# Preparing the experts' first weights in the convolution, and adding the second bias in the tail

**Profiler page.** How to read it: one execution, slowest core, us unless ns; L and a number is a source line. 1 busy time by engine, 2 the same in 40 slices (tenths; PEclk the granted TensorE clock), 3 DMA queues, 4 the chain that set the end, 5 groups by cost and what they waited for, 6 DMA issues and landing times.

```text
span 288.6 us, 5833 instructions
## 1 busy us (share of the span) xinstructions
PE 220.9 (77%) x1877; PEld 174.1 (60%) x1877; DVE 187.1 (65%) x541; ACT 109.0 (38%) x242; POOL 138.8 (48%) x173
## 2 busy tenths in 40 slices
PE   0659999699999895974927497965999689699242
PEld 0335979699999895852504021324999688699220
DVE  3999999793376877698072548122897677677132
ACT  2454080003200224277253461203776567567100
POOL 2499400854976000017755536010488776677531
PEclk9959999989999997898685555555899999999855
DMA  6800350300000080001110101371666667662193
GB/s 191 319 0 1 129 254 8 140 0 3 0 3 0 3 291 14 2 0 55 47 48 28 46 18 57 89 244 35 201 215 219 212 206 247 202 227 94 45 320 112
DMA packets 21692, 31.23 MB, mean 108 GB/s; under 512 B 3336, under 2 KB 13968, under 8 KB 21264
## 3 DMA queue, kind: packets, MB, share of 16 engines
q1 hardware_dynamic: 17136, 24.08, 24.9%
q0 software_dynamic: 2272, 4.69, 4.9%
q10 hardware_dynamic: 2256, 2.10, 2.2%
HBM read 14.90 MB, written 6.73 MB: 75 GB/s over the span
## 4 chain that ended last, share of the span: by engine, by line
PE 55%; DVE 14%; SPq 9%; DMA 7%; issue 7%; ACT 3%; POOL 1%; ACTq 1%; POOLq 0%
PE ps L1062 19%; PE ps L1015 6%; PE ps L1205 5%; SPq L396 4%; PE ps L1032 4%; SPq L371 3%; PE ps L1215 3%; PE ps L1089 2%; SPq L394 2%; PE ps L1207 2%; DMA ar_qf<-rank_rows 2%; DMA ar_t<-expert_rows 2%; PE ps L1295 2%; PE ps L1115 2%; DMA ar_ln<-in_x_tok 1%
## 5 line engine op out<-in xcount | busy, mean ns | idle before, releaser
L329 POOL TENSOR_TENSOR ar_t<-bandf,pwt 128x640 f32<-128x640 f32 (+1 forms) x48 | 50.5, 1091 | 37.9 <-PE ps L1062 29.0
L439 POOL DMA_INDIRECT expert_rows<-ar_t,rt x32 | 31.1, 971 | 57.6 <-ACT ar_t L584 49.1
L1062 PEld LDWEIGHTS ps<-ar_x,ar_t 128*128 128x128 f32 x480 | 55.1, 193 | 1.2 <-issue 1.2
L1062 PE MATMUL ps<-ar_x,ar_t 128*128 128x128 f32 (+2 forms) x480 | 55.7, 276 | 0.0
L452 POOL DMA_INDIRECT rank_rows<-ar_t x39 | 38.5, 987 | 27.2 <-ACT ar_t L477 17.2
L1015 PE MATMUL ps<-ar_ln 128*128 128x128 f16 x468 | 34.4, 226 | 0.3 <-DVE ar_ln L968 0.3
L1015 PEld LDWEIGHTS ps<-ar_ln 128*128 128x128 f16 x468 | 31.1, 102 | 1.1 <-DVE ar_ln L968 0.7
L477 ACT ACTIVATE ar_kv<-ps 128x512 f32<-128x512 f32 x16 | 8.7, 597 | 54.7 <-PE ps L1077 45.7
L976 DVE SCALAR_TENSOR_TENSOR ar_t<-ar_t 128x512 f16<-128x512 f32 x39 | 27.0, 693 | 1.3
L477 ACT ACTIVATE ar_t<-ps 128x512 f32<-128x512 f32 x39 | 23.3, 597 | 9.9 <-PE ps L1015 9.5
L1295 PE MATMUL ps<-w2p,ar_t 128*128 x312 | 26.1, 221 | 0.0
(11 more groups left out here) (143 smaller groups left out, 374.2 us busy)
## 6 DMA issues: line engine op xcount, KB each, us to landing
ar_ln<-w1p SPq DMA_DIRECT2D x39, 256.0 KB
ar_t<-expert_rows SPq DMA_DIRECT2D x39, 65.0 KB
w2raw<-in_w SPq DMA_DIRECT2D x1, 2048.0 KB, 8.4
ar_kv<-in_w SPq DMA_DIRECT2D x1, 2048.0 KB, 8.1
bandf<-in_band SPq DMA_DIRECT2D x3, 640.0 KB, 7.3
ar_ln<-in_x_tok SPq DMA_DIRECT2D x4, 256.0 KB, 4.2
ar_u<-in_x_ch ACTq DMA_DIRECT2D x1, 1024.0 KB, 4.9
ar_qf<-rank_rows SPq DMA_DIRECT2D x4, 256.0 KB, 4.9
```

The costliest lines, as they stand in the source:

```text
L329: ins = engine.tensor_tensor(out[:, o, g0:g1], band, w.unsqueeze(2).unsqueeze(3).broadcast_to(shape), ALU.mult)
L439: pool.indirect_dma_start(rows_d, bass.IndirectOffsetOnAxis(ap=posu[:, r * NT + t:r * NT + t + 1], axis=0), rr[r][:, t, :], None).then_inc ...
L1062: ins = mm_(out[:, :, y0:y1], th[h % 2][:, at:at + P], xpv[ty][:, :, g, y0 + dy:y1 + dy], start=dy == 2, stop=dy == 1)
```

**Old kernel.**

| | before |
|---|---|
| median of 3 runs | 292.88 us |
| the profiled execution's own time | 290.42 us |
| its span in the profile | 288.6 us |
| TensorE matmul busy | 220.9 us (77%) |
| VectorE busy | 187.1 us (65%) |
| ScalarE busy | 109.0 us (38%) |
| GpSimd busy | 138.8 us (48%) |
| the chain that ended last: TensorE, VectorE | 55%, 14% of the span |

**Reference program.**

```python
x = x + conv_ref(_ln_c(x), w_qkv, w_dw, w_pw, w_proj, bn...)
t = _to_tokens(x)
t = t + ffn_ref(_ln_t(t), W_g, w1, b1, w2, b2)

def conv_ref(x, ...):
    qkv = _conv(x, w_qkv)
    agg = _conv(_conv(qkv, w_dw, groups=C3), w_pw, groups=3 * DIM)
    qkv = jnp.concatenate([qkv, agg], axis=1)
    q, k, v = split(qkv)
    vk = jnp.einsum('bhds,bhes->bhde', v_with_ones, relu(k))
    out = jnp.einsum('bhde,bhes->bhds', vk, relu(q))
    ...
def ffn_ref(x, W_g, w1, b1, w2, b2):     # B, S, H, E, K = 8, 512, 128, 8, 2
    probs = softmax(jnp.einsum('bsh,he->bse', x, W_g))
    top_w, top_idx = jax.lax.top_k(probs, K)
    h = gelu(jnp.einsum('bsh,ehf->bsef', x, w1) + b1)
    expert_out = jnp.einsum('bsef,efh->bseh', h, w2) + b2
    return sum over the 2 chosen experts of top_w * expert_out
```

**Change tried.** Row 0 of `w1` is now given as an array of its own, spread over all partitions by a transfer into the buffer of `qf[1]` (with zeros in partition 0), and subtracted by GpSimd between and after the last Toeplitz builds. The bias `b1` takes the place of row 0 in the array that is loaded. `w1` is loaded in two halves over the raw `w2`, so the splitting of both into float16 parts lies in the convolution. `b2` by the gates is a product at the end that starts the banks to which the results are then transposed. The value-key products of the first branch are split round Toeplitz group 4, and those of the second come after group 10. GpSimd waits for the second normalisation of VectorE before it builds the first matrix.

```diff
@@ sync
-            sp.wait_ge(s_aex, 8)
-            sp.dma_start(w1raw, w1_d).then_inc(s_w1raw, 16)
+            sp.wait_ge(s_fw, 2 * CH)
+            sp.wait_ge(s_kv0t, 2 * CH)
+            for i in range(2):
+                if i:
+                    sp.wait_ge(s_w1s, E // 2)
+                sp.dma_start(row0, w1r_d[0:1, i * NTOK:(i + 1) * NTOK].broadcast_to([P, NTOK])).then_inc(s_row, 16)
+                sp.wait_ge(s_row, 32 * i + 16)
+                zeros = pad_d[0:NT, 0:C].rearrange("t c -> () t c")
+                sp.dma_start(row0[0:1, :].rearrange("p (t c) -> p t c", c=C), zeros).then_inc(s_row, 16)
+                sp.wait_ge(s_wl, (i + 1) * E // 2)
+                a = slice(i * E // 2 * F, (i + 1) * E // 2 * F)
+                sp.dma_start(wraw[:, a], w1_d[:, a]).then_inc(s_w1raw[i], 16)
             sp.wait_ge(s_tz, 12)
-            sp.dma_start(b1raw, b1_d).then_inc(s_b1raw, 16)
-            sp.dma_start(frow, frow_d).then_inc(s_b1raw, 16)
@@ gpsimd
+            def w1_less_row(k):
+
+                pool.wait_ge(s_row, 32 * (2 * k // E + 1))
+                pool.wait_ge(s_w1raw[2 * k // E], 16)
+                a = slice(k * F, (k + 1) * F)
+                nc.gpsimd.tensor_tensor(wraw[:, a], wraw[:, a], row0[:, k % 4 * F:(k % 4 + 1) * F], ALU.subtract).then_inc(s_w1s, 1)
+
+            pool.wait_ge(s_xn[0], 2)
             toeplitz(0, 0, GG // 4)
             toeplitz(0, GG // 4, GG // 2)
             toeplitz(1)
             toeplitz(3)
             toeplitz(4)
+            for k in range(E // 2):
+                w1_less_row(k)
             toeplitz(5)
+            for k in range(E // 2, E):
+                w1_less_row(k)
@@ scalar
+            for k in range(E):
+                w2_hi(k)
             kv1_out(0)
             for k in range(E // 2):
-                w2_hi(k)
+                w1_hi(k)
             kv1_out(1)
             root(slice(NT, SC), s_bnr, 1, s_bnd)
             for k in range(E // 2, E):
-                w2_hi(k)
-            act.wait_ge(s_b1raw, 32)
-            copy(b1hi, b1raw, S).then_inc(s_b1p, 1)
+                w1_hi(k)
...
-                if c:
-                    w1_hi(2 * c - 2)
-                    w1_hi(2 * c - 1)
-            w1_hi(E - 2)
-            w1_hi(E - 1)
@@ vector
             back1(4)
+            for k in range(E // 2):
+                w2_lo(k)
             back1(5)
+            for k in range(E // 2, E):
+                w2_lo(k)
...
             norm0(3)
             for k in range(E // 2):
-                w2_lo(k)
+                w1_lo(k)
...
             back1(10)
             for k in range(E // 2, E):
-                w2_lo(k)
+                w1_lo(k)
             back1(11)
             back2(2)
...
-                else:
-                    w1_lo(2 * c - 2)
-                    w1_lo(2 * c - 1)
...
-            w1_lo(E - 2)
-            w1_lo(E - 1)
...
-            for c in range(CH):
-                dve.wait_ge(s_bx, c + 1)
-                a = slice(c * CN, (c + 1) * CN)
-                v.tensor_tensor(x2[:, a], ps[2 + c % 2], x2[:, a], ALU.add).then_inc(s_xb, 1)
@@ tensor
             toeplitz(2)
             toeplitz(3)
-            kv_product(0)
+            kv_product(0, (0, 1))
             toeplitz(4)
+            kv_product(0, (2, 3))
             toeplitz(5)
             kv1(0)
             for n in range(6, 10):
                 toeplitz(n)
                 numerators0(n - 6)
             kv1(1)
+            toeplitz(10)
             kv_product(1)
-            toeplitz(10)
             toeplitz(11)
...
-                mm_(ps[k % 2], const("lessrow"), w1raw[:, k * F:(k + 1) * F], start=True, stop=False)
-                for i, part in enumerate((b1hi, b1lo)):
-                    ins = mm_(ps[k % 2], frow[:, k * P:(k + 1) * P], part, start=False, stop=i == 1)
...
-                mm_(ps[2 + c % 2], b2s[0:E, :], gt[:, c % 2 * CN:(c % 2 + 1) * CN], start=True, stop=True).then_inc(s_bx, 1)
...
-            pe.wait_ge(s_xb, CH)
+            pe.wait_ge(s_gc, CH)
             load_experts()
...
+            pe.wait_ge(s_b2s, 1)
+            pe.wait_ge(s_fxl, TILES)
+            pe.wait_ge(s_ge1, TILES)
+            pe.wait_ge(s_y, TILES)
+            for c in range(PC):
+                mm_(ps[c][:, 0:PN], b2s[0:E, :], gt[:, c * PN:(c + 1) * PN], start=True, stop=False)
             for c in range(PC):
                 pe.wait_ge(s_ysum[c % 2], c // 2 + 1)
                 for i in range(PN // P):
                     a = c * PN + i * P
-                    ins = nc.tensor.transpose(ps[c][:, i * P:(i + 1) * P], yb[0][:, a:a + P], ident)
+                    ins = mm_(ps[c][:, i * P:(i + 1) * P], yb[0][:, a:a + P], ident, start=False, stop=i == PN // P - 1)
                 ins.then_inc(s_yt, 1)
```

More of the change, by code:

```diff
@@ L63 @@
 UN = 1.0 / (S * S)
-_W = [("ident", P), ("lessrow", P), ("ones", P), ("hm", P), ("hm8", HEADS),
+_W = [("ident", P), ("ones", P), ("hm", P), ("hm8", HEADS),
       ("iota", E), ("ebase", E + 1), ("jt", TAB), ("ids", 2 * NT)]
@@ L83, in constants @@
     put("ident", np.eye(P))
-    put("lessrow", S * np.eye(P) * (p[:, None] > 0) - S * (p[:, None] == 0) * (p[None, :] > 0))
     put("ones", 1.0)
@@ L99, in half_constants @@
     return np.concatenate([p[:, None] < p[None, :], np.ones((P, P), bool)], 1).astype(np.float16)
[L102 to L106, removed]
 def padding():
@@ L113, in padding, with build @@
     return a
-def build(nc, cst_d, half_d, frow_d, pad_d, x_tok, x_ch, wq_d, band_d, pw_d, wproj_d, bn_d, wg_d, w1_d, b1_d, w2_d, b2_d, out_d):
+def build(nc, cst_d, half_d, pad_d, x_tok, x_ch, wq_d, band_d, pw_d, wproj_d, bn_d, wg_d, w1_d, w1r_d, w2_d, b2_d, out_d):
     rows_d = nc.dram_tensor("expert_rows", [DUMMY + SPARE * P, ROW], F32, kind="Internal").ap()
@@ L159, in build @@
         w2v = w2p[:].rearrange("p (k s h) -> p k s h", s=2, h=C)
-        w2raw = sb("w2raw", E * F)
+        wraw = sb("wraw", E * F)
         b2s = sb("b2s", C)
@@ L171, in build @@
         ar_kv.again()
-        w1raw = ar_kv(E * F)
+        gt = ar_kv(NTOK)[0:E]
         rt = sb("rt", 512 + K * NT * E)
@@ L189, in build @@
         qf = [ar_qf(NTOK) for _ in range(2)]
+        row0 = qf[1]
         ar_qf.again()
@@ L208, in build @@
         otc = [ar_x(CN) for _ in range(2)]
-        b1raw, b1hi, b1lo = (ar_x(F, dt)[0:E] for dt in (F32, F16, F16))
-        frow = ar_x(E * P, F16)[0:E]
         BW = GG * KS * WW
         bandf = [sb(f"bandf{i}", BW) for i in range(2)]
-        gt = bandf[0][0:E, 0:2 * CN]
         aex = [sb("aex0", B * NW)[:], bandf[1][:, 0:B * NW]]
@@ L264, in build @@
         s_band = [sem(f"band_loaded{i}") for i in range(2)]
-        s_w1raw, s_w2raw, s_b1raw, s_b1p = sem("w1_loaded"), sem("w2_loaded"), sem("b1_loaded"), sem("b1_parts")
+        s_w1raw, s_w2raw = [sem(f"w1_loaded{i}") for i in range(2)], sem("w2_loaded")
+        s_row, s_w1s = sem("row0_spread"), sem("w1_less_row0")
         s_fill = sem("rows_filled")
-        s_wproj, s_w1x, s_wh, s_wl = sem("wproj_loaded"), sem("w1_less_first_row"), sem("w_hi"), sem("w_lo")
-        s_b2s, s_gm, s_gt, s_gc, s_bx, s_xb = (sem(n) for n in ("b2_scaled", "gates_by_expert", "gates_transposed", "gates_copied", "b2_by_gates", "x2_with_b2"))
+        s_wproj, s_wh, s_wl = sem("wproj_loaded"), sem("w_hi"), sem("w_lo")
+        s_b2s, s_gm, s_gt, s_gc = (sem(n) for n in ("b2_scaled", "gates_by_expert", "gates_transposed", "gates_copied"))
         s_pads = sem("pads_zero")
@@ L352, in _ @@
             sp.dma_start(bandf[0][:], band_d[:, 2 * BW:3 * BW]).then_inc(s_band[0], 16)
-            sp.dma_start(w2raw[:], w2_d).then_inc(s_w2raw, 16)
-            sp.wait_ge(s_aex, 8)
-            sp.dma_start(w1raw, w1_d).then_inc(s_w1raw, 16)
+            sp.dma_start(wraw[:], w2_d).then_inc(s_w2raw, 16)
+            sp.wait_ge(s_fw, 2 * CH)
[10 more added lines that the diff above has]
+                sp.dma_start(wraw[:, a], w1_d[:, a]).then_inc(s_w1raw[i], 16)
             sp.wait_ge(s_tz, 12)
-            sp.dma_start(b1raw, b1_d).then_inc(s_b1raw, 16)
-            sp.dma_start(frow, frow_d).then_inc(s_b1raw, 16)
             sp.dma_start(tri_ones, half_d).then_inc(s_half, 16)
@@ L525, in w2_hi @@
                     act.wait_ge(s_w2raw, 16)
-                copy(w2v[:, k * FB:(k + 1) * FB, 0], w2raw[:, k * F:(k + 1) * F].rearrange("p (k h) -> p k h", h=C), S).then_inc(s_wh, 1)
+                copy(w2v[:, k * FB:(k + 1) * FB, 0], wraw[:, k * F:(k + 1) * F].rearrange("p (k h) -> p k h", h=C), S).then_inc(s_wh, 1)
             def w1_hi(k):
-                act.wait_ge(s_w1x, k + 1)
-                copy(w1v[:, k, 0], ps[k % 2]).then_inc(s_wh, 1)
+                act.wait_ge(s_w1s, k + 1)
+                copy(w1v[:, k, 0], wraw[:, k * F:(k + 1) * F], S).then_inc(s_wh, 1)
             for half in range(2):
@@ L600, in _ @@
                     o_copy(c + 2)
-                if c:
-                    w1_hi(2 * c - 2)
-                    w1_hi(2 * c - 1)
```

(35 more changed lines are left out.)

**Outcome.** Faster: a run takes 7.8% less time than it did.

The changed kernel takes 268.13 us (median of 4 runs, 264.69 to 268.96) where the kernel before takes 291.62 us (median of 4, 288.50 to 293.70), a ratio of 0.9225 with a 95% interval of 0.9044 to 0.9405. The median is 23.5 us lower. Ratios in this document are formed from fast runs alone (those within 1.5% of the fastest run of their kernel), so they differ a little from the quotient of the medians, and where the two disagree the ratio counts.

What follows compares the result with a forecast made beforehand. The prediction took the token stage's TensorE, VectorE and ScalarE chain as the bound, with GpSimd's scatters next. The first tile 25 us earlier and about 6 us from the convolution made 31 us off: 262 us, range 255 to 271 us.

Steps and rivals of the forecast that it cites:

- The main term: Token stage: with the w1 products gone, 32 scatters are the bound and the first tile comes 25 us earlier.
- the gain of the convolution: Convolution: about 6 us off from the normalisation wait and split value-key products, less the cost of four low parts.
- the forecast of 173 us for the first tile: End of token stage: scatters from 128.75 to near 169 us, then landing and load of the first tile.
- landing and first load: Between the last scatter and the expert stage: estimated at 2 us each.
- the normalisation without GpSimd beside it: Convolution: GpSimd waits until the second normalisation is done; with the small operations before it, about 3.7 us back.
- the split value-key products: Convolution: splitting them saves about 3 us of waiting for masks.
- four low parts before the last turn: Convolution, VectorE before the last transpose: four low parts may cost 1 to 2 us.
- the bias products would hide under the load of the results: Tail: the bias products moved there hide under the loading of the results; no size given.
- one strong way to a slower kernel: Second half of the weights arrives late; VectorE and the chunk chain stand still some 35 us, giving 296 us.
- GpSimd's eight subtractions: Convolution: eight subtractions of about 1 us each fit in GpSimd's gaps.

**Why the prediction was right, and where it was not.**

The forecast was 262 us with a range of 255 to 271 us, faster with near certainty. The measured 268.13 us lies in the range, and 23.5 us were gained where 31 were forecast. The main term held, the gain of the convolution was lost whole, and one term, the longer expert stage, was missing. In the traces the two misses, 6.0 and 3.8 us, account for the 9.5 us between the 31 forecast and the 21.5 by which the profiled executions differ. That the medians differ by 2 us more brought the number nearer to the forecast, and that part is luck.

**The main cause: the token stage.** The forecast said that with TensorE's `w1` products gone from the token stage, GpSimd's 32 scatters would be the bound, and the first tile would be ready 25 us earlier. In the trace the first transpose of the expert stage comes at 172.70 instead of 197.93 us, 25.2 us earlier, with the first scatter at 128.75 us in both. From first scatter to first transpose it takes 43.95 us, of which 40.6 are scatters that never wait for their rows; it took 69.18 us before. Of the 25.2 us, 10.3 are scatters that end earlier; 15.0 lay between the last scatter and the first transpose, where low parts of `w1`, the bias products and the load of expert numbers stood. The same 43.9 us came out with the bias products put back in front of the experts (267.03 us in all) and with the convolution's old order (275.25 us). With the bias products alone moved to the tail, the kernel took 286.24 us against 290.13, and the ratio, 0.9939 (0.9881 to 0.9996), stands for about 1.8 us. So the cause of the measured gain is the preparation of `w1` leaving the chain of TensorE, ScalarE and VectorE in the token stage; once it is gone, the move of `b2` adds nothing measurable. Which part of that preparation weighed most, its products, copies or subtractions, was not separated.

That the forecast of 173 us for the first tile came within 0.3 us is partly luck. It took 1.23 us for a scatter, by dividing over 28 scatters the issue time of only some of them, and rounded the sum up to 40 us; the spacing was 1.27 us. Against that, landing and first load took 3.3 us from the end of the last scatter, where 4 were forecast.

**The step that failed: the convolution.** The forecast gave it 6 us: 3.7 for the normalisation without GpSimd beside it, 3 for the split value-key products, less 1 to 2 for four low parts before the last turn; these add up to 4.7 to 5.7. It measured 0.0 us. The start times of TensorE's work in the two traces show where it went (us):

| stretch on TensorE | before | after | difference |
|---|---|---|---|
| start to the first Toeplitz group | 26.69 | 24.09 | -2.60 |
| from there to the first value-key products | 24.92 | 26.54 | +1.62 |
| from there to group 6 | 19.23 | 15.44 | -3.79 |
| from there to group 9 | 16.21 | 21.30 | +5.09 |
| from there to the first work after the last group | 21.58 | 20.63 | -0.95 |
| from there to the numerators of the second branch | 3.88 | 5.08 | +1.20 |
| from there to the first scatter on GpSimd | 16.24 | 15.67 | -0.57 |

So the terms that the forecast named were near: the second normalisation ended 3.3 us earlier, of which 2.6 reached TensorE, the stretch with the split value-key products became 3.8 us shorter, and at the end, where four low parts stand before the last turn, 1.2 us were lost. Two terms were not in the sum, and they ate the rest. One is the clock in the first two Toeplitz groups, 1.6 us: they took 10.81 us at a granted clock of 0.84, where they had taken 9.19 at 1.00. The other is the 5.1 us between groups 6 and 9. The three changes of order without anything else brought the first scatter from 128.75 to 123.92 us. The sum of the forecast left out the eight low parts of `w2` that the change puts between the turns of groups 4, 5 and 6 (a turn is VectorE's transposition of a finished Toeplitz group, on which TensorE's next work waits). Before the change VectorE had room there, 2.19 us of waiting between the turns of groups 4 and 5 and 6.02 us between those of 5 and 6. With the new order alone it has none and 4.23 us, and beside GpSimd's Toeplitz build they take 1.35 us each where they took 0.62. TensorE then also ran group 8 partly at the lower clock, 6.03 instead of 4.64 us. With these low parts left out, the first scatter came at 123.99 us, 4.8 us earlier, and the kernel took 264.05 us.

The Trainium skill, page "SBUF — State Buffer", section "Who interferes with whom", says that a VectorE instruction with two SBUF inputs contends with a GpSimd instruction that reads SBUF, which is the case of these low parts; the 1.35 and 0.62 us agree. The forecast had counted a slowing beside GpSimd for the normalisation (2.88 instead of 1.11 us), and did not apply one to the operations that the change put beside GpSimd.

**The missing term: the expert stage.** The forecast took it as unchanged; from first transpose to the landing of the last store it took 78.71 instead of 74.89 us. Before, TensorE was the last to be ready, and SyncE had loaded six tiles and read the next table entries by then; the first reload was issued 0.6 us after the first transpose. Now the tiles are the last to be ready, and it comes 7.2 us after. With the entries read ahead of the wait for the scatters, the last store was issued 74.13 us after the first transpose, and 76.39 to 78.04 us after it in the changed kernel and three variants without that: some 2.3 us. The clock differed little: over the first 9.1 us of the stage it was 0.69 in the kernel before and 0.65 in the changed one. The rest, 1.5 us, was not pinned down: two executions that started this stage with the same head start differ by 2.5 us (72.65 us to the issue of the last store in the kernel before, 75.15 us with only the convolution's order changed, at a clock of 0.64).

**The tail.** That the bias products would hide under the load of the results held: they ran from 248.18 to 252.84 us, before the first results could be transposed at 256.17, and from the landing of the last store to the end it is 15.7 us, and was 15.8. The transposes, now made as products that add to the bias, did become heavier, 32 in 6.36 us where 16 took 1.27 us for each four, but the end did not move by it.

**The danger that did not come.** The forecast named one strong way to a slower kernel: the second half of `w1` arriving so late that VectorE stands still behind it, for 296 us. It did not happen. GpSimd waited 1.36 us for that half, at 93.22 us, and had subtracted its row by 99.63; VectorE turned to its low parts only at 108.14 us. GpSimd's eight subtractions took 11.6 us instead of the 8 that were forecast, and TensorE did not wait for the matrices that were built between them.

**What to carry to other kernels.**

When work is moved into the idle time of an engine, cost it beside what the neighbouring engine does at that moment, and look for that idle time in the schedule after the other changes, not in the page before: here eight operations that fitted before the reordering ate 4.8 us after it. When a chain is taken away, the next bound can be read from the page, by the count and spacing of the operations that waited behind it (32 scatters at 1.27 us are 40.6 of the 43.95 us of the new stage). And an engine that was early because of the old bound loses its head start with it, so add what it then has to do in the open.

**What the runs showed of the hardware that was not expected.**

- Contention between VectorE and GpSimd slows both in the same stretch: eight low parts took 10.8 us where four had taken 2.49 alone, while the eight operations of the Toeplitz build beside them went from 9.88 to 12.57 us.
- The first two Toeplitz groups on TensorE took 10.81 us in three of the traces with the new order (granted clock 0.84 in the changed kernel) and 9.19 us in two others (1.00 where the bias products were put back). TensorE had waited 1.82 to 1.86 us just before in all five, so this wait does not tell them apart. So an execution can lose 1.6 us of the gain at the start, and one of the same order need not.
- A small constant (16 KB) that took 1.60 us to land took 5.01 us when the convolution ended 7.3 us earlier. The 2048 KB load of `w1`, issued at 97.85 us, was still under way until about 106.6 us there, and the constant, issued at 101.86, landed at 106.87; in the kernel before that load was over at 108.8 us and the constant was issued at 109.17. That it was this load that held it back is read from these times and was not tried by a run.
